# First hidden matmul of layer 0 on f32 edge attributes instead of three stored bf16 parts

### Which function is being tuned?

```python
f_s, f_v = linear(x) * a                                # per node
h = gelu(edge_attr_8 @ Wfc1 / sqrt(8))                  # layer 0, per edge
h = gelu(h @ Wfc2 / sqrt(64)); w = h @ Wfc3 / sqrt(64)
# layer 1: h = silu(edge_attr_16 @ fc_W1 / sqrt(16)); w = h @ fc_W2 / sqrt(64)
mid = [w0*gs*y0, w3*<gv,y1>, (w1*gs) y1, (w2*gv) y0]    # gs, gv = f[src]; y = edge_attr_4
z = segment_sum(mid, dst)
x = layernorm(x + own(x) + out(z))                      # after each layer
```

### What was edited?

The kernel no longer splits the edge attributes or the hidden weights, and stores and loads no parts. Layer 0 loads its 16 rows of f32 attributes with one DMA, as layer 1 does, and both layers' first hidden matmul contracts over the first 32 partitions (rows 16 to 31 of layer 0's attributes are zeros from the memset).

```diff
+EA_ROWS = 32
-        self.ea_counts = 48 if n == 0 else 16
+        self.ea_counts = 16
@@ load_group
-            if L.deep:
-                for lo, n in ((0, 3), (3, 3), (6, 2)):
-                    rows = slice(lo * 2 * L.attrs, (lo + n) * 2 * L.attrs)
-                    sp.dma_start(ea_parts[rows, b, :],
-                                 parts_dram[0:n, at].rearrange("a g r n -> a (g r) n")).then_inc(ea_in, 16)
-            else:
-                sp.dma_start(ea[0:2 * L.attrs, b, :], L.ea[at].rearrange("a r n -> (a r) n")).then_inc(ea_in, 16)
+            sp.dma_start(ea[0:2 * L.attrs, b, :], L.ea[at].rearrange("a r n -> (a r) n")).then_inc(ea_in, 16)
@@ SyncE, first stage
             for c in range(4):
                 load0(c - c % 2, c % 2)
-                if c < 2:
-                    load_piece(0, c)
             with sp.Fori(2, CHUNKS // 2) as j:
                 for b in range(2):
                     load0(j * 2, b)
-                    store_parts(j * 2 - 4, b)
-                    load_piece(j * 2 - 2, b)
-            for c in range(CHUNKS - 4, CHUNKS):
-                store_parts(c - c % 2, c % 2)
-                if c < CHUNKS - 2:
-                    load_piece(c - c % 2 + 2, c % 2)
-            for b in range(2):
-                sp.wait_ge(s[f"parts_out{b}"], 16 * (CHUNKS // 2))
@@ first_hidden
-            if L.deep:
-                return mm(hid1_ps[:, :], wh1[:, :], ea_parts[:, b, :])
-            return mm(hid1_ps[:, :], wt[L.n][:, W_H1:W_H2], ea[:, b, :])
+            return mm(hid1_ps[:, :], wt[L.n][0:EA_ROWS, W_H1:W_H2], ea[0:EA_ROWS, b, :])
@@ VectorE, first stage
-                    split_hidden_weights(dve)
-            chunks(dve, lambda i, b: split_piece(dve, i, b))
```

More of the change, by code:

```diff
@@ L51 @@
 QUADS = -(-CH // QUAD)
-PIECE = GROUPS * GROUP * 8 // P // CHUNKS
 W_PARTS = (0, 0, 0, 1, 1, 1, 2, 2)
@@ L182, in build @@
     acc_dram = [nc.dram_tensor(f"acc{l}", (ROWS, ZW), F32).ap() for l in range(2)]
-    parts_dram = nc.dram_tensor("parts", (3, GROUPS, 2 * layers[0].attrs, HID), BF16).ap()
-    parts_v = parts_dram.rearrange("a g r n -> a (g r n)").rearrange("a (p n) -> p a n", p=P)
-    ea8_v = dram["ea8"].rearrange("g r n -> (g r n)").rearrange("(p n) -> p n", p=P)
     x_in = dram["x"].rearrange("(p k) n -> p k n", k=NT)
@@ L213, in build @@
         ea = sb("ea", [P, UNROLL, HID])
-        ea_parts = sb("ea_parts", [P, UNROLL, HID], BF16)
-        wh1 = sb("wh1", [P, P], BF16)
         bases = sb("bases", [P, GROUPS + 1], I32)
@@ L256, in build @@
         shift = sb("shift", [P, 2, CH])
[L258 to L264, removed]
         worst = sb("worst", [P, 12])
@@ L274, in build @@
             "consts_in", "bases_in", "attr_in", "memsets", "weights_in0", "weights_in1", "weights_scaled", "dst_in",
-            "span_step", "span_sum", "flag_set", "tick", "w_split_step", "split_step", "split", "piece_in0", "piece_in1",
-            "parts_out0", "parts_out1")}
+            "span_step", "span_sum", "flag_set", "tick")}
         ns = [{n: sem(f"n{k}_{n}") for n in (
@@ L1199, in look_at_dst @@
             assert count[0] == SPAN_STEPS
[L1201 to L1237, removed]
         @block.vector
```

### What does the profiler show before the change?

The page is one execution under the profiler, slowest core; times in us unless marked ns, Lnnn a source line. Parts: engine busy times, 40 slices in busy tenths (PEclk is TensorE's granted clock), DMA queues, the critical chain, the costliest instruction groups (busy, mean ns, idle before and its releaser), DMA issues.

```text
span 4440.1 us, 85829 instructions
## 1 busy us (share of the span) xinstructions
PE 3762.0 (85%) x21014; PEld 2857.0 (64%) x21208; DVE 2714.7 (61%) x9078; ACT 1434.9 (32%) x4373; POOL 3184.9 (72%) x3210
## 2 busy tenths in 40 slices
PE   6689898988888989888788889898888889899980
PEld 3467666766666667666556666676666666666760
DVE  7565565565565556565585666666666666666657
ACT  5233333333333333333272222222222222222224
POOL 3677777777777777777437777777777777777763
PEclk9799999999999999999898999999999999999995
DMA  9433333333333333333243333333333333333334
GB/s 344 117 86 87 86 87 86 88 86 86 88 86 86 87 84 88 86 85 87 73 130 78 82 83 81 83 82 83 83 83 82 82 82 82 83 83 82 82 75 147
DMA packets 412988, 416.03 MB, mean 94 GB/s; under 512 B 176528, under 2 KB 347024, under 8 KB 412944
## 3 DMA queue, kind: packets, MB, share of 16 engines
q0 software_dynamic: 150528, 257.10, 23.7%
q1 hardware_dynamic: 234144, 131.84, 10.7%
q10 hardware_dynamic: 28272, 26.60, 1.8%
HBM read 349.21 MB, written 66.03 MB: 94 GB/s over the span
## 4 chain that ended last, share of the span: by engine, by line
POOL 54%; issue 24%; DMA 9%; DVE 6%; PE 3%; ACT 1%; SPq 1%; POOLq 0%; DVEq 0%; ACTq 0%
POOL gath L431 54%; DMA gath<-f,ints 5%; PE bank L722 3%; DMA ysb<-in_y 2%; DMA xn<-in_ea 1%; DVE prod L944 1%; DVE prod L941 1%; ACT two L652 1%; DVE stats L1120 1%; DVE prod L947 1%; SPq L306 1%; DVE gath L1237 0%; DVE resid L1110 0%; DVE std L1126 0%; DMA weights<-in_w 0%
## 5 line engine op out<-in xcount | busy, mean ns | idle before, releaser
L431 POOL DMA_INDIRECT gath<-f,ints x3136 | 3067.4, 978 | 976.1 <-issue 942.6
L722 PEld LDWEIGHTS bank<-sel,prod 128*128 128x128 f32 x12544 | 1677.7, 199 | 1080.1 <-DVE prod L947 740.4
L722 PE MATMUL bank<-sel,prod 128*128 128x64 f32 x12544 | 1691.2, 280 | 458.3 <-DVE prod L947 437.2
L722 PE MATMUL bank<-weights,h 128*128 128x384 f32 x3136 | 1364.1, 518 | 10.5 <-issue 0.4
L941 DVE TENSOR_TENSOR prod<-bank,gath 128x256 f32<-128x256 f32 x1568 | 661.8, 422 | 600.9 <-PE bank L722 517.6
L928 DVE TENSOR_TENSOR gy<-gath,ysb 128x768 f32<-128x768 f32 x392 | 376.5, 960 | 1010.1 <-DMA gath<-f,ints 1010.1
L722 PEld LDWEIGHTS bank<-weights,h 128*128 128x128 f32 x3136 | 551.3, 198 | 217.8 <-issue 169.7
L944 DVE TENSOR_TENSOR prod<-bank,gath 128x192 f32<-128x192 f32 x1568 | 545.5, 348 | 0.0
L533 ACT ACTIVATE zB<-bank 96x128 f32<-96x128 f32 (+1 forms) x784 | 213.8, 273 | 1000.8 <-PE bank L722 992.1
L548 ACT ACTIVATE h<-bank 128x512 f32<-128x512 f32 x588 | 351.4, 598 | 485.1 <-PE bank L722 465.9
L592 ACT ACTIVATE zsum<-bank 128x161 f32<-128x161 f32 x392 | 120.1, 306 | 997.0 <-PE bank L722 990.4
(11 more groups left out here) (85 smaller groups left out, 2254.6 us busy)
## 6 DMA issues: line engine op xcount, KB each, us to landing
gath<-f,ints POOLq DMA_INDIRECT x3136
acc<-zsum SPq DMA_DIRECT2D x392, 80.5 KB, 2.2
ea_parts<-parts SPq DMA_DIRECT2D x392, 48.0 KB
rows_in<-acc SPq DMA_DIRECT2D x28, 563.5 KB, 3.6
f<-two ACTq DMA_DIRECT2D x28, 560.0 KB, 3.8
ea<-in_ea SPq DMA_DIRECT2D x196, 64.0 KB
parts<-gath SPq DMA_DIRECT2D x14, 672.0 KB, 7.3
rows_in<-in_x SPq DMA_DIRECT2D x14, 560.0 KB, 7.0
```

The source lines that it names most:

```text
L431: nc.gpsimd.indirect_dma_start(g_out, None, f_dram[l][:, :], bass.IndirectOffsetOnAxis(ap=idx, axis=0)).then_inc(done, 16)
L722: return nc.tensor.matmul(out, lhsT, rhs, start=start, stop=stop)
```

### What were the times without the change?

| What | Value |
| --- | --- |
| Median of 3 runs | 4410.04 us (4397.48 to 4412.91) |
| Span of the profiled execution | 4440.1 us |
| PE busy | 3762.0 us (85%) |
| GpSimd (POOL) busy | 3184.9 us (72%) |
| VectorE (DVE) busy | 2714.7 us (61%) |
| ScalarE (ACT) busy | 1434.9 us (32%) |
| Chain that ended last | POOL 54%, issue 24%, DMA 9%, DVE 6%, PE 3% |
| Gathers, line 431, x3136 | 3067.4 us busy, mean 978 ns, idle before them 976.1 us |
| First and last gather start | 137.6 us and 4317.4 us |

### What happened to the run time?

Run time went down by 0.93%.

The changed kernel takes 4370.07 us (median of 4 runs, 4364.88 to 4371.27) against 4411.46 us before: ratio 0.9907, 95% interval 0.9891 to 0.9923, 41 us faster. Measured again later, beside the kernel before, the same kernel took 4340.36 us against 4391.62 us, ratio 0.9879 (0.9862 to 0.9895), 51 us faster.

What follows compares the result with a forecast made beforehand. The prediction took PE as the first stage's nearest floor and GpSimd's gathers as the edge loop's pacemaker: 4410 - 30 (first stage) - 50 (layer 0) = 4330 us, 8 times in 10 between 4300 and 4375.

Steps and rivals of the forecast that it cites:

- The first stage: Node work before the first gather: dropping the split's loads, stores and VectorE chain saves about 30 us, between 18 and 42.
- The floor that was used for the size: First stage: PE as nearest floor of the remaining node work, needing 89 of some 120 us at 74% busy.
- GpSimd as pacemaker: Edge loop: GpSimd sets the pace, its gathers following each other with 0.30 us of idle time.
- The f32 matmul fits into PE's slack: Layer 0: at most 1.08 us a group more on PE, against 1.50 us idle, so it costs nothing.
- The cause of the stretched gathers: Layer 0: gathers take 1.22 instead of 0.95 us while SyncE issues three loads of parts; one load brings layer 1's pace.
- milder rival: Layer 0: stretched gathers have another cause than the loads, only the first stage gains, about 4380 us; no separate chance given.
- The size for layer 0: Edge loop of layer 0: at most 0.29 us by 196 groups, 57 us; taken as 50 for late groups.
- yardstick: Layer 1's pace, 10.10 us a group against layer 0's 10.39, which layer 0 was expected to come near.

### Why was the prediction right in its range and wrong in its account?

The kernel was forecast at 4330 us, between 4300 and 4375, and took 4370.07 us. The direction and the range held; the gain was 41 us where 80 was forecast. That the time fell into the range, 5 us from its upper end, owes something to luck: the cause given for layer 0 was wrong, and a loss in layer 1 was missing.

**What decided the time.** The edge loop is paced by GpSimd's gathers, each 0.945 to 0.949 us plus 0.305 us of idle time, 1959 to 1964 us for a layer's 1568. What varies is how many gathers start while VectorE runs an instruction with two inputs in SBUF. Such a gather is lengthened by what is left of that instruction 0.13 us after the gather's start. The dtype and the height of the first matmul change how often that happens; the traces suggest that they do so through TensorE's rhythm, which decides when VectorE's instructions fall. In layer 0, f32 instead of bf16 cut the lengthening from 73.8 to 12.7 us in the first profiles of both kernels, and from 44.0 to 8.3 us in the second ones. With the bf16 matmul alone put back, neither split nor loads, it was 50.0 us again and the kernel took 4395.9 us instead of 4340.4. The first stage gave 28 us more. Layer 1 gave back 16 to 20 us.

**The first stage: right in its cause and size.** The forecast took 30 us, from PE's busy share, for the stage without the split. The first gather moved from 137.6 to 109.2 us, 28.4 us. With split and store kept, it started at 137.3 us. The floor that was used for the size was not what the stage ended on, though: from 50 to 100 us PE was busy for 39.4 of 50 us, and the chain went through PE, ScalarE and the stores of f in turn. So the size is nearer than the reasoning behind it.

**GpSimd as pacemaker: right.** No variant in either layer departed from 1959 to 1964 us plus the lengthening of its gathers.

**The f32 matmul fits into PE's slack: right as to PE, wrong in calling it free of effects.** The slack was read as 1.50 us a group from one group. Over layer 0 of the kernel before PE idled 225 us, 1.15 us a group, and 62 us in the kernel after. PE is busy for 484.8 of 500 us in layer 0 and still no gather waits for it. The matmul cost PE 0.95 us a group, where at most 1.08 us was put: from a group's last scatter to the next scatter a median of 2.83 us passes, against 1.89 us in the second profile of the kernel before. But the matmul was far from neutral: it brought the gain of layer 0 that was credited to the loads.

**The cause of the stretched gathers: wrong.** The forecast said that they run while SyncE issues three loads of parts, and that one load would free them. Three loads of the same sizes, put back beside the f32 matmul, left the kernel at a ratio of 0.9903, against 0.9907 and 0.9879 without them. In layer 0 of the kernel before, 333 gathers overlapped those loads with no VectorE instruction of two SBUF inputs at their start, and none of them was lengthened. The forecast had named another cause than the loads as a milder rival, but with only the first stage gaining then (about 4380 us). The cause was indeed another, and layer 0 gained all the same. The lesson lay in the timeline of the kernel before: the gather of 1.22 us at 1007.90 us had VectorE's multiplication of sel, from 1007.61 to 1008.30 us, across its start, and another gather under such loads, at 1214.40 us, kept its 0.95 us. Shortening that one instruction in the kernel before, with all loads in place, made it 25 us faster.

**The size for layer 0: somewhat too large, and near by luck.** It was taken as 50 us, from the excess of layer 0 over layer 1 in a single profile whose execution was 29 us above the median. The first pair of profiles shows 61 us. The second shows 36 us, but with an execution of the kernel before that was 19 us below the median of its chip. The measured medians (41 and 51 us faster), less the first stage's 28 to 29 us and with layer 1's loss of 16 to 20 us added back, leave 29 to 42 us for layer 0, an estimate.

**Layer 1: the term that was missing.** The forecast treated layer 1 as untouched and only as a yardstick. The change also cut its first matmul from 128 to 32 rows. That made nothing shorter (1.12 us against 1.08), kept the next weight load behind it, and put 0.33 us more between the last scatter of a group and the next one. Layer 1 then took 1999.4 us instead of 1983.4 in one pair of profiles and 1987.4 instead of 1967.3 in the other (taken on two chips), with the granted clock at 0.90 instead of 0.96. With 128 rows in both layers, the kernel took 4329.4 us, a ratio of 0.9839, and layer 1 was back at 1971.3 us and at a clock of 0.97, where two variants with 32 rows took 1985.0 and 1991.9 us on the same chip. By the ratios (0.9839 against 0.9879 and 0.9907) this missing term is 18 to 30 of the 40 us between forecast and result. The rest fits the size taken for layer 0, which is not shown more closely than the estimate above.

**What stays open.** That the height of the matmul lengthens layer 1 is shown by the run; that it works through VectorE's phase is read from traces, where 34.7 of the 35.4 us of lengthening end with two-input instructions of VectorE (18.2 us with the multiplication of sel by ysb, 11.5 us with gy). A longer stretch on PE doesn't simply mean more lengthening. In layer 0 the lengthening was 44.0 us (kernel before, second profile) and 50.0 us (bf16 matmul put back) at 1.89 us from a group's last scatter to the next one, 7.5 us at 2.50 us (128 rows), and 8 to 20 us at 2.83 us; no run moved the phase by itself. Why fewer rows go with a lower clock isn't settled, and whether the 0.33 us or the lower clock lengthens layer 1 isn't separated. In the first pair of profiles PE idled less in layer 1 and not more, 96 us in all against 237 us.

### What carries over to other kernels?

When the pacing engine shows no waits but its instructions vary in length, look at what other engines run at the moment of their start, and not only at what runs beside them. Here an instruction of VectorE across that moment cost up to 0.6 us in the kernel before, and one that started over 75 ns later cost nothing. Then count the cases in which the suspected cause stood alone: that count was in the trace before any run. A cheaper or dearer instruction on an engine with slack can then move the total either way through the phase, so take such a term from more than one profile, and give it a range. And read every line of a diff for whom else it reaches: a slice shared by both layers took back a quarter to over a half of what the change brought in layer 0.

### What did the runs show of the hardware?

- A gather issue of 0.95 us is lengthened by a VectorE tensor_tensor with two SBUF inputs that is running at its start, to 1.57 us at most in the kernel before and 1.74 us in the kernel after. The loss is what is left of that instruction 0.13 us after the gather's start. With a start 50 ns or more before the gather it came every time (141 of 141), with one 75 to 500 ns after it never (0 of 928), and in between it went by the instruction. Under products with one PSUM input no gather of 471 was held. This was seen for f32 tensor_tensor and an indirect DMA issued by GpSimd.
- An f32 matmul of 512 columns took 1.12 us over 32 rows and 1.08 us over 128. Behind it, weight loading sat idle for 0.76 us instead of 0.24 us (medians over the groups). The Trainium skill, "TensorE: Matmul & The Clock Gate", section "Step-by-step: what each phase is for", says that the time of a weight load goes by its columns and not by its rows, and that a weight load is pulled ahead of running matmuls when row groups don't conflict or when it targets the background buffer. The first agrees: the load of 32 rows took a median of 184 ns and that of 128 rows 192 ns. As to the second, the load of 128 rows behind a 32-row matmul was not pulled ahead as it was behind a 128-row one; which condition it missed isn't shown.
- One program differed in lengthening by 30 us in layer 0 between two executions (73.8 and 44.0 us).
